# One value group of 512 queries for each key block, in place of two of 256

**Trace summary.** The page is one execution under the profiler, slowest core; times in us unless marked ns, Lnnn a source line. Parts: engine busy times, 40 slices in busy tenths (PEclk is TensorE's granted clock), DMA queues, the critical chain, the costliest instruction groups (busy, mean ns, idle before and its releaser), DMA issues.

```text
span 807.3 us, 15286 instructions
## 1 busy us (share of the span) xinstructions
PE 743.0 (92%) x5437; PEld 377.4 (47%) x5438; DVE 585.6 (73%) x1566; ACT 428.3 (53%) x638; POOL 161.1 (20%) x262
## 2 busy tenths in 40 slices
PE   5587789999999999999999999999999999999993
PEld 4365533343343333433333333343457667777772
DVE  7877889888989898898888877777315844444427
ACT  1678755455756666577566666657653312222220
POOL 4000131201010101010010100111110047777730
PEclk8887899999999999999999999999999999999996
DMA  5000000000000000000000000000067013333327
GB/s 201 1 1 1 1 1 1 1 2 1 1 27 2 2 1 2 1 1 1 28 1 1 2 1 1 2 1 1 28 276 164 18 54 99 102 104 104 98 91 273
DMA packets 14626, 34.26 MB, mean 42 GB/s; under 512 B 2283, under 2 KB 8907, under 8 KB 14347
## 3 DMA queue, kind: packets, MB, share of 16 engines
q1 hardware_dynamic: 7939, 18.99, 7.1%
q0 software_dynamic: 4512, 12.33, 5.0%
q10 hardware_dynamic: 2112, 2.10, 0.8%
HBM read 23.05 MB, written 10.35 MB: 41 GB/s over the span
## 4 chain that ended last, share of the span: by engine, by line
PE 78%; DVE 11%; ACT 4%; issue 4%; DMA 1%; POOL 1%; SPq 0%; DVEq 0%; POOLq 0%; ACTq 0%
PE ps L1369 18%; PE ps L1326 16%; PE ps L1353 13%; PE ps L1446 7%; PE ps L1479 5%; PE ps L1254 3%; PE ps L1198 2%; PE ps L1302 2%; PE ps L1292 2%; PE ps L1334 2%; PE ps L1394 2%; PE ps L1217 2%; DVE part L1037 2%; DVE unread L1041 2%; PE ps L1432 1%
## 5 line engine op out<-in xcount | busy, mean ns | idle before, releaser
L739 ACT ACTIVATE probs<-ps 128x1024 f32<-128x1024 f32 (+3 forms) x320 | 282.6, 897 | 181.2 <-PE ps L1353 180.4
L1037 DVE TENSOR_REDUCE part<-ps 128x1 f32<-128x512 f32 x384 | 256.1, 688 | 42.3 <-PE ps L1326 38.6
L1326 PE MATMUL ps<-big 96*128 96x512 bf16 (+3 forms) x640 | 215.0, 359 | 13.0 <-DVE part L1041 6.3
L1369 PE MATMUL ps<-probs,V 128*32 128x256 f32 (+1 forms) x2304 | 178.2, 381 | 3.0 <-ACT OT L715 2.2
L1353 PE MATMUL ps<-big 99*128 99x512 bf16 (+3 forms) x640 | 170.6, 349 | 3.4 <-POOL probs L575 2.9
L1041 DVE CUSTOM_DVE_ANT_0 unread<-ps,maskq 128x128 f32<-128x128 f32 (+3 forms) x256 | 121.0, 486 | 16.5 <-PE ps L1326 12.8
L1326 PEld LDWEIGHTS ps<-big 96*128 96x128 bf16 x640 | 60.0, 97 | 154.8 <-DVE part L1037 56.2
L1369 PEld LDWEIGHTS ps<-probs,V 128*32 128x32 f32 x2304 | 45.8, 108 | 102.3 <-issue 84.9
L1353 PEld LDWEIGHTS ps<-big 99*128 99x128 bf16 x640 | 57.5, 99 | 50.0 <-issue 9.7
L558 POOL CAST M<-neg 128x16 bf16<-128x16 f32 x16 | 3.5, 220 | 365.8 <-DVE neg L1049 365.8
L575 POOL TENSOR_SCALAR_AFFINE_SELECT probs<-probs 128x512 f32<-128x512 f32 x64 | 40.5, 635 | 152.4 <-ACT probs L739 152.3
(11 more groups left out here) (164 smaller groups left out, 746.7 us busy)
## 6 DMA issues: line engine op xcount, KB each, us to landing
big<-wgu SPq DMA_DIRECT2D x1, 5632.0 KB
xn<-ys SPq DMA_DIRECT2D x16, 256.0 KB, 4.8
big<-wdn SPq DMA_DIRECT2D x1, 2816.0 KB
x_sb<-x SPq DMA_DIRECT2D x4, 512.0 KB, 6.4
xd<-xn ACTq DMA_DIRECT2D x4, 512.0 KB, 3.2
out<-x_sb SPq DMA_DIRECT2D x8, 256.0 KB, 3.3
probs<-xd,tok_i POOLq DMA_INDIRECT x47
ys<-probs,row_i POOLq DMA_INDIRECT x47, 2.4
```

The lines of the kernel that those rows point to most:

```text
L739: act.activation(probs[:, m % PSLOT, 2 * h:2 * h + 2, lo:CW], ps[:, SCB + 2 * h:SCB + 2 * h + 2, lo:CW], ACT.Exp, scale=SCALE).then_inc(ex ...
L1037: dve.tensor_reduce(part[:, u % DEEP, hh, r, k:k + 1], src, AX.X, ALU.max).then_inc(ring_used, 1)
L1326: pe.matmul(bank[:, 0:w], Qs[0:KROW, GH * g + hh, t:t + P], Ks[0:KROW, g, CW * k:CW * k + w], start=True, stop=True).then_inc(ring_ready, 1)
L1369: o = pe.matmul(ps[VC * hh:VC * hh + VC, OB, lo:hi], V[:, j, g, :], probs[:, m % PSLOT, hh, lo:hi], start=(j == 0 and h == 0), stop=(j == ...
```

**Starting point.**

| what | before |
|---|---|
| time, median of 3 runs | 809.17 us (807.13 to 813.84) |
| profiled execution's span | 807.3 us |
| TensorE matmul busy | 743.0 us (92%) |
| VectorE busy | 585.6 us (73%) |
| ScalarE busy | 428.3 us (53%) |
| value matmuls, L1369 | 178.2 us busy, 2304 instructions, 18% of the chain that ended last |
| maxima's matmuls, L1326 | 215.0 us busy, 640 instructions, 16% of the chain |
| score matmuls, L1353 | 170.6 us busy, 640 instructions, 13% of the chain |
| exponentials, L739 | 282.6 us busy, 320 instructions |

**Reference program.**

```python
x = x + attention(layernorm(x), Wq, Wk, Wv, Wp)
x = x + ffn(layernorm(x), gate_w, w_gate_up, w_down, shared_gate_up, shared_down)
...
scores = jnp.einsum('bkgtd,bksd->bkgts', Qg, K) * scale
scores = jnp.where(causal, scores, jnp.finfo(scores.dtype).min)
attn = jax.nn.softmax(scores, axis=-1)
out = jnp.einsum('bkgts,bksd->bkgtd', attn, V)
```

**Modification.** In the list of the work the two value groups of a step, each of 256 queries, become one of 512, after the second score half of the next step and after all four shares of the maxima. The group waits for what its first half waited for.

```diff
--- before.py
+++ after.py
@@ -177,20 +177,18 @@
         if more:
             order.append(("score", m + 1, 0))
         take_maxima(start[m], q, u)
-        if m:
-            order.append(("values", m - 1, 0))
         take_maxima(start[m] + q, q, u)
         if more:
             order.append(("score", m + 1, 1))
         take_maxima(start[m] + 2 * q, q, u)
+        take_maxima(start[m] + 3 * q, q, u)
         if m:
-            order.append(("values", m - 1, 1))
-        take_maxima(start[m] + 3 * q, q, u)
+            order.append(("values", m - 1))
         if m in STEPS_TO:
             take(u - 1, start[m])
 
     n = LAST
-    order += [("up", 0), ("values", m, 0), ("values", m, 1), ("take", u), ("up", 1), ("turn", u), ("gate", 0),
+    order += [("up", 0), ("values", m), ("take", u), ("up", 1), ("turn", u), ("gate", 0),
               ("hide", 0), ("turn_out", n, 0), ("turn_out", n, 1), ("up", 2), ("gate", 1), ("project", n, 0),
               ("project", n, 1), ("stats", n), ("root", n), ("down", 0), ("hide", 1), ("norm", n),
               ("apply", n, 0), ("apply", n, 1), ("apply", n, 2), ("apply", n, 3),
@@ -565,7 +563,7 @@
                     pool.wait_ge(neg_step, 4 * u + 4)
                     pool.tensor_copy(M3[:, b, :, :, 2], nd2[:, b]).then_inc(m3_ready, 1)
                     splits += 1
-                elif e[0] == "values" and e[2] == 0 and e[1] in DIAG:
+                elif e[0] == "values" and e[1] in DIAG:
 
                     m = e[1]
                     u, j = STEPS[m]
@@ -1354,10 +1352,10 @@
                                       Qs[0:SROW, GH * g + 2 * h + q, CW * c + lo:CW * (c + 1)], start=True, stop=True)
                     s.then_inc(s_ready, 1)
                 elif e[0] == "values":
-                    _, m, h = e
+                    m = e[1]
                     u, j = STEPS[m]
                     c, g = UNITS[u]
-                    lo, hi = max(h * CW // 2, P * (j - CT * c)), (h + 1) * CW // 2
+                    lo = max(0, P * (j - CT * c))
                     if m in DIAG:
                         pe.wait_ge(masked, DIAG.index(m) + 1)
                     else:
@@ -1365,12 +1363,9 @@
                     if j == 0 and u:
                         pe.wait_ge(o_copied, u)
                     for hh in range(GH):
-                        if lo < hi:
-                            o = pe.matmul(ps[VC * hh:VC * hh + VC, OB, lo:hi], V[:, j, g, :], probs[:, m % PSLOT, hh, lo:hi],
-                                          start=(j == 0 and h == 0), stop=(j == key_blocks(c) - 1),
-                                          skip_group_check=True)
-                    if h == 1:
-                        o.then_inc(pv_done, 1)
+                        o = pe.matmul(ps[VC * hh:VC * hh + VC, OB, lo:CW], V[:, j, g, :], probs[:, m % PSLOT, hh, lo:CW],
+                                      start=(j == 0), stop=(j == key_blocks(c) - 1), skip_group_check=True)
+                    o.then_inc(pv_done, 1)
                 elif e[0] == "turn":
                     u = e[1]
                     pe.wait_ge(o_copied, u + 1)
```

**After the run.** Change in run time: +1.4%.

The change made the kernel slower: 820.44 us median of 4 runs (818.34 to 821.91) against 808.15 us (807.12 to 813.84; a fourth run has joined the three of the table above), a ratio of 1.0144 with a 95% interval of 1.0103 to 1.0184. The profiled execution spans 820.1 us. The first scores of the attention start at 107.7 us (before: 106.1), its last value group starts at 608.6 us (before: 595.4). So 11.5 of the 12.8 us that the span grew lie in the attention.

What follows compares the result with a forecast made beforehand. The prediction took TensorE to bound the attention until VectorE runs full. From 809 us it took 30 saved by TensorE and added 7 for bank waits: 786 us, range 777 to 802.

Steps and rivals of the forecast that it cites:

- What TensorE saves: Attention value groups: merging saves 0.22 to 0.24 us a step over 128 merged steps, 28 to 31 us in all.
- TensorE sets the pace: In the attention TensorE is busy 78.70 of 80 us, VectorE 70.85, and VectorE's maxima mostly wait for TensorE.
- until VectorE runs full: In the attention TensorE's savings shorten the path up to this limit; VectorE's share would go from 0.89 to 0.95.
- The return from the banks: A full step's fourth maximum waits for one of three banks, returning 0.05 to 0.1 us a step, about 7 us.
- The way to the other side: Banks fill at each value group, VectorE then starves, both lose 0.3 us a step: 815 us; slower by over 1%: 0.05.

**Why the prediction was wrong.**

I forecast 786 us, a gain of 22 us. The kernel took 820.44, a loss of 12. The main cause has two parts. TensorE did save its 31 us, but moving the value group behind all the maxima of a step made TensorE wait for VectorE, whose reading of the three banks, with the half-clock time that came along, took all of it back; and moving it also put GpSimd's masks behind its splits, which cost another 11 us and made the sum a loss. With the masks alone put back to their old place the kernel took 808.03 us, 1.0009 times the time before (0.9984 to 1.0035), against 1.0144 for the change: a difference of 1.35%, 10.9 us. With the masks put back and VectorE reading half of each plain maximum (420 ns rather than 685) it took 775.21 us, 27.0 us less than the kernel before with the same short maxima (802.19). That cut of VectorE's reading gained 32.8 us in the changed kernel with its masks put back, and only 5.8 us in the kernel before.

Point by point:

- **What TensorE saves (28 to 31 us): the size was right, the reason wrong.** At their shortest spacings the attention's matmul groups took 459.1 us before and 427.4 after. But I put the saving down to the number of groups. With two groups of 256 back to back at the new place the kernel took 820.73 us, the same as with one of 512, and the pair held TensorE for 1.01 us against 1.00. The cost is paid at a change between the values and other matmuls, not for a group.
- **"TensorE sets the pace", "until VectorE runs full": this step failed.** I took it that what TensorE saves shortens the step, took VectorE's room from its average share (0.89 from 240 to 320 us) and expected the share to rise to 0.95. In those 80 us it fell to 0.84 instead, and both engines lost time: VectorE empties the three banks and runs dry while TensorE does 1.0 us of values and 0.4 of scores, and then does not catch up before TensorE needs the next bank. In one step read from the trace it stood dry for 0.43 us, and TensorE then had 0.60 us from its fourth maximum to its fifth, where a free bank needs 0.22. The share of busy time did not show how much room there was within a step.
- **The return from the banks (7 us): the term that was mis-sized.** I reckoned that waiting for a free bank would return 0.05 to 0.1 us in a step with four maxima. It returned 0.15: such steps went from 3.06 to 2.96 us, 0.10 saved where steps with three saved 0.25. And the list has steps with five, which gave back 0.45: they went from 3.29 to 3.49 us. Over the attention, with the masks put back, standing at full clock rose by 23.4 us (27.1 to 50.5) and half clock took 9.4 us more (3.2 to 12.6): 33 us in place of 7, if all of the half clock is counted to it. In the changed kernel the standing between one maximum and the next alone went from 6.5 to 39.2 us.
- **The masks: not in the sum at all.** I read the diff's GpSimd line as a change of form. It binds the mask's place in GpSimd's list to the value group's. In the changed kernel the value groups waited 6.7 us for masks in three places, 3.3 before (3.10 at the longest, 1.26 there before; GpSimd had sat 8.89 us for VectorE ahead of a split), and the half clock behind two of these waits lengthened what followed.
- **The way to the other side (815 us, both engines starved): the right mechanism, too strong.** I had named the starving of VectorE behind the group and put it at 0.3 us in every step, more than the saving. Against the 0.25 us that a step with three maxima saves, it took 0.45 us with five and 0.15 with four. With the masks put back it brings the time to 808 us, not to 815; the rest of the loss is the masks. That 815 lies near the measured time is in part luck.

The place of the group matters less than I thought when I read the trace. With one group of 512 between the first maxima of a step, masks early, the kernel took 805.45 us (a ratio of 0.9959, 0.9936 to 0.9982), against 1.0009 with the group at the end and the masks early. Steps with four and five maxima gained there (2.87 and 3.16 us), but new waits, 6.3 us for ScalarE's copy at the start of units among them, took it back. I did not separate those further.

How the 33 us that came back divide between the waits and the clock as causes stays open in part. The two go together only in part: half-clock time in the attention was back to 6.8 us with both kinds of waits reduced, but stood at 27.3 us with only VectorE's reading cut and at 20.5 us with only the masks put back. Each of these is one execution, and executions of one kernel differ: with the masks put back ten runs took 804.98 to 812.34 us, at mean granted clocks of 0.952 to 0.969. No run changed the clock alone. Nor did any run change the number of banks: the short maxima show that VectorE's reading time is the cause, but they cut its whole load with it, so it is not shown that a fourth bank would have kept the gain.

**What to carry to other kernels.**

A merge that saves time on the leading engine also makes a longer stretch in which that engine feeds nobody: count the buffers between it and the next engine against that stretch, for the fullest step and not only the usual one, before counting the saving. When an entry of a shared work list moves, go through every engine that acts on that entry; here GpSimd's mask moved too, ended up behind an operation that waits for VectorE, and that turned a change worth nothing into a loss of 1.4%. And before crediting a fixed cost to an instruction, see whether two of them back to back pay it twice.

**What the runs showed of the hardware that was not expected.**

Two groups of fp32 value matmuls back to back take as long as one of twice the columns (1.01 and 1.00 us); standing alone, a group of 256 holds TensorE for 0.57 us, so two cost 1.14. This holds ahead of bf16 matmuls and ahead of an fp32 transpose alike.

The clock can fall behind short idling. In the changed kernel TensorE was idle for 3.10 us up to 155.23, 1.93 us up to 206.03, 2.70 us up to 520.22 and 1.84 us up to 553.94, and a half-clock stretch of 3.4 to 6.8 us began within a microsecond after each. But idle times of this size neither always bring it nor are needed for it. With the masks put back and short maxima, an idle time of 1.93 us up to 189.19, behind the same kind of wait as at 206.03 (a maximum's matmul for a copy by VectorE), was followed by no half clock in the rest of the attention. And the longest stretch (114.3 to 128.0) began behind idle times of at most 0.52 us (from 103 us on). In that stretch a value group of 384 queries took 1.51 us, against 0.85 at full clock.

The Trainium skill, in "TensorE: Matmul & The Clock Gate", section "A second HAM failure mode: psum-queue depth-cycling", tells of a kernel in which cycling through PSUM banks idles TensorE briefly and often, so that its clock swings between the two levels. This case's traces agree in part: the attention was at half clock for 30.7 us with the bank waits and the late masks and for 6.8 with both reduced, but still for 27.3 us with the bank waits alone reduced, so they do not show that the bank waits by themselves made the clock swing.
